# Activations of an expert pass turned two passes ahead, loads reordered, and result stores issued from ScalarE

## What was changed

- `rows_turn` and `split_rows` of piece m + 2 (before: m + 1) are done in pass m; that of piece 1 moves into the last attention unit. `load_rows(2)` is issued ahead of `load_parts(3)`, and each later `load_rows` is one piece further ahead.
- `first(m, 1)` comes after the attention values that are still to be done in pass 0.
- The chain of the last 512 tokens begins in pass 2 instead of pass 1; from `x2_turn` on it stays where it was.
- The weights of the last two passes are loaded after the 5th and the 8th gather (before: both after the 8th).
- The three stores of the gathered blocks are issued by ScalarE (before: GpSimd, the first one between the 16th and the 17th gather).

```diff
@@ -135,7 +135,7 @@
                    (_first[NG + 2] + 3, _first[NG + 2] + 4, *(_first[NG + 3] + k for k in (2, 3, 4, 5, 6)))))
         _last = ("choose", "rank")
     else:
-        _when = (N_STEPS + k for k in (1, 2, 3, 4, 5, 6, 7, 7, 8, 9, 10, 10, 11, 11, 12, 13, 14))
+        _when = (N_STEPS + k for k in (2, 3, 4, 5, 6, 7, 7, 8, 8, 9, 10, 10, 11, 11, 12, 13, 14))
         _last = ("gates", "gates_turn", "b2_add")
     for _n, _what in zip(_when, (*NORM_PARTS * ("normalise",), "project", "norm_2", "root_2", "root_2_end", "norm_2x", "x2_turn",
                                  "logits", "route", "shares", "top", *_last)):
@@ -143,6 +143,7 @@
 for _k in range(PLAN_PARTS):
     at_step(FIRST_STEP[-2] + 3 + _k, "plan", _k)
 at_step(FIRST_STEP[-1] + 6, "rows_turn", 0)
+at_step(FIRST_STEP[-1] + 9, "rows_turn", 1)
 at_step(N_STEPS + 11, "x_split", NB - 1)
 for _b in range(NB - 1):
     at_step(N_STEPS + N_SORTED + (6, 8, 9)[_b], "gather", _b)
@@ -151,6 +152,7 @@
     if _t + 2 >= N_SORTED:
         at_step(N_STEPS + _t + 2, "piece_turn", _t)
 LAST_SIDE = max(SIDE)
+LATE_PARTS = {(0, 1, 0): N_PASS - 2, (0, 1, 3): N_PASS - 1}
 
 
 MISC_USERS = ("q_operand", "small_weights", "expert_weights", "project", "x2_turn", "logits", "rank", "gates_turn",
@@ -162,8 +164,8 @@
     for n in range(LAST_SIDE + 1):
         yield from (w for w in SIDE.get(n, ()) if w[0] in MISC_USERS)
         m = n - N_STEPS
-        if 0 < m + 1 < N_SORTED and m >= 0:
-            yield "rows_turn", m + 1
+        if 0 <= m < N_SORTED - 2:
+            yield "rows_turn", m + 2
         if 2 <= m < N_SORTED:
             yield "piece_turn", m - 2
 
@@ -540,12 +542,6 @@
                 else:
                     nc.gpsimd.dma_start(to, w_dram[P * (t - N_SORTED):P * (t - N_SORTED) + P, :]).then_inc(parts_in[t % W_BUFS], 16)
 
-            def send_out(b):
-                pool.wait_ge(out_ready, b + 1)
-                tiles = slice(TB * b, TB * b + TB)
-                nc.gpsimd.dma_start(out.rearrange("a (i p) d -> p (a i) d", p=P)[:, tiles, :], x_sb[:, tiles, :]
-                                    ).then_inc(out_sent, 16)
-
             def load_rows(t):
 
                 pool.wait_ge(misc_filled, MISC_USE["rows_turn", t - 2] if t >= 2 else MISC_USE["q_operand", len(UNITS) - 1])
@@ -571,10 +567,12 @@
             load_rows(0)
             load_rows(1)
             for t in range(W_BUFS):
+                if t == W_BUFS - 1:
+                    load_rows(2)
                 load_parts(t)
             for m in range(N_SORTED):
-                if m + 2 < N_SORTED:
-                    load_rows(m + 2)
+                if m + 3 < N_SORTED:
+                    load_rows(m + 3)
                 if m >= 1:
                     load_parts(m + 3)
             for t in range(N_SORTED + 3, N_PASS - 2):
@@ -588,14 +586,8 @@
                         nc.gpsimd.indirect_dma_start(y_got[:, b, k, i, :], None, y_sorted,
                                                      bass.IndirectOffsetOnAxis(y_index[:, b, k, i:i + 1].bitcast(U32), 0)
                                                      ).then_inc(y_fetched[b], 16)
-                if b == 0:
-                    load_parts(N_PASS - 2)
-                    load_parts(N_PASS - 1)
-                if b == 1:
-                    send_out(0)
-            send_out(1)
-            send_out(2)
-            pool.wait_ge(out_sent, 16 * (NB - 1))
+                        if (b, k, i) in LATE_PARTS:
+                            load_parts(LATE_PARTS[b, k, i])
 
         @block.scalar
         def _(act):
@@ -698,6 +690,13 @@
                         act.wait_ge(ring_drained, s + 1)
                         fs = slice(2 * half, 2 * half + 2)
                         nc.scalar.copy(h_hi[:, m % 2, fs, :], h_sb[:, m % 2, fs, :]).then_inc(h_high, 1)
+
+            for b in range(NB - 1):
+                act.wait_ge(out_ready, b + 1)
+                tiles = slice(TB * b, TB * b + TB)
+                nc.scalar.dma_start(out.rearrange("a (i p) d -> p (a i) d", p=P)[:, tiles, :], x_sb[:, tiles, :]
+                                    ).then_inc(out_sent, 16)
+            act.wait_ge(out_sent, 16 * (NB - 1))
 
         @block.vector
         def _(dve):
@@ -1206,8 +1205,8 @@
                     dve.wait_ge(y_ready, gated)
                 for what, a in sorted(SIDE.get(n, ()), key=lambda w: (w[0] == "o_copy") == (n < N_STEPS)):
                     side(what, a)
-                if 0 <= m < N_SORTED - 1:
-                    split_rows(m + 1)
+                if 0 <= m < N_SORTED - 2:
+                    split_rows(m + 2)
                 if 0 <= m < N_PASS:
                     h_rest(m, 0)
 
@@ -1460,8 +1459,6 @@
                     first(m, 0)
                 for what, a in SIDE.get(n, ()):
                     side(what, a)
-                if 0 <= m < N_PASS:
-                    first(m, 1)
                 if n == 0:
                     weights(7, EARLY_W)
                 if n < N_STEPS:
@@ -1471,8 +1468,10 @@
                     keep_warm(3)
                 for done in values_at(n):
                     values(done)
-                if 0 <= m < N_SORTED - 1:
-                    side("rows_turn", m + 1)
+                if 0 <= m < N_PASS:
+                    first(m, 1)
+                if 0 <= m < N_SORTED - 2:
+                    side("rows_turn", m + 2)
                 if 0 <= m - EXPERT_LAG < N_PASS:
                     second(m - EXPERT_LAG)
                 if 2 <= m < N_SORTED:
```

## The program it belongs to

```python
x = x + attention(layernorm(x))            # 16 heads of 8, chunked causal mask with lookahead
xn = layernorm(x)
probs = softmax(xn @ gate_w.T)             # 8 experts
p, idx = top_k(probs, 2)
h = gelu(xn @ w1[:, e].T + b1[e])          # 512 wide, for the two experts e of each token
y = h @ w2[:, e].T + b2[e]
out = x + sum(p * y)
```

## Baseline

| What | Value |
|---|---|
| time, median of 3 runs | 513.0 us |
| profiled execution: its own time, its span | 512.29 us, 510.6 us |
| TensorE matmul busy over the span | 436.1 us (85%) |
| ScalarE busy over the span | 404.7 us (79%) |
| TensorE busy in 370 to 420 us | 50.0 of 50 us |
| TensorE busy in 340 to 360 us | 16.3 of 20 us |
| TensorE busy in 470 to 480 us | 5.92 of 10 us |
| granted clock in 350 to 360, 360 to 370, 370 to 380 us | 0.96, 0.87, 1.00 |
| the 24 indirect gathers on GpSimd (L588): busy, idle before them | 29.4 us, 7.3 us |
| first gather begins, last gather ends | 456.24 us, 494.68 us |
| last result DMA issues: GpSimd, SyncE | 498.89 us, 499.23 us |

### One profiled run, no edit

One profiled execution on the slowest core, in us unless ns is written; L12 is line 12 of the kernel. 1 busy time (PEld: TensorE's weight loads), 2 busy tenths in 40 slices (PEclk: granted clock), 3 DMA queues, 4 the chain that ended last, 5 costly groups with the idle time before them and its releaser, 6 DMA issues.

```text
span 510.6 us, 8600 instructions
## 1 busy us (share of the span) xinstructions
PE 436.1 (85%) x3223; PEld 212.8 (42%) x3223; DVE 292.8 (57%) x727; ACT 404.7 (79%) x499; POOL 145.7 (29%) x152
## 2 busy tenths in 40 slices
PE   1975889879999999899999999997999998899750
PEld 1875222223222323222122212225788886687630
DVE  6798694676534554522475542115778869556571
ACT  1468879878999989999989999998687788678420
POOL 6111000210060000058891432012233420028760
PEclk9998999999999999999999999999899999999895
DMA  7505911000010200014453021604576775764611
GB/s 196 172 22 182 401 39 20 6 8 12 12 54 1 72 6 7 10 35 156 195 227 115 24 71 51 208 6 129 157 246 217 240 242 198 241 226 124 239 57 41
DMA packets 24729, 59.53 MB, mean 117 GB/s; under 512 B 3512, under 2 KB 11112, under 8 KB 20848
## 3 DMA queue, kind: packets, MB, share of 16 engines
q0 software_dynamic: 6992, 37.75, 21.9%
q1 hardware_dynamic: 14480, 14.67, 9.9%
q10 hardware_dynamic: 3216, 6.55, 3.5%
HBM read 35.88 MB, written 20.99 MB: 111 GB/s over the span
## 4 chain that ended last, share of the span: by engine, by line
PE 32%; ACT 27%; issue 13%; POOL 6%; DVE 5%; DMA 0%; ACTq 0%; DVEq 0%; POOLq 0%
ACT probs L673 25%; PE pv L1415 8%; PE ring L1437 7%; PE pv L1453 6%; POOL y_got L588 6%; PE ring L1398 4%; PE misc L1217 3%; DVE probs L1186 1%; PE misc L1307 1%; PE misc L1316 1%; DMA y_got<-y_sorted,y_index 0%; ACT h_sb L695 0%; DVE h_lo L1175 0%; POOL w_parts L541 0%; ACT h_hi L700 0%
## 5 line engine op out<-in xcount | busy, mean ns | idle before, releaser
L673 ACT ACTIVATE probs<-ring 128x1024 f32<-128x1024 f32 (+10 forms) x316 | 270.4, 1024 | 21.7 <-PE ring L1398 20.9
L1415 PE MATMUL pv<-probs,v_op 128*32 128x512 f32 (+11 forms) x1376 | 158.6, 533 | 9.5 <-DVE probs L1186 8.3
L1398 PE MATMUL ring<-q_op,k_op 64*128 64x512 bf16 (+11 forms) x688 | 107.2, 348 | 13.6 <-ACT probs L673 6.5
L1186 DVE TENSOR_TENSOR probs<-probs,mask 128x400 f32<-128x400 f32 (+11 forms) x76 | 46.2, 629 | 73.3 <-ACT probs L673 73.0
L1398 PEld LDWEIGHTS ring<-q_op,k_op 64*128 64x128 bf16 x688 | 27.0, 93 | 143.4 <-ACT probs L673 123.6
L1175 DVE TENSOR_TENSOR h_lo<-h_sb,h_hi 128x1024 fp32r<-128x1024 f32 x42 | 51.1, 1219 | 17.5 <-ACT h_hi L700 17.5
L513 POOL DMA_INDIRECT x_sorted<-xn,slots x24 | 24.6, 1025 | 123.5 <-DVE slots L1075 117.1
L1453 PE MATMUL pv<-h_hi,w_parts 128*128 128x512 f32 x160 | 53.8, 397 | 0.0
L1415 PEld LDWEIGHTS pv<-probs,v_op 128*32 128x32 f32 x1376 | 27.9, 108 | 53.7 <-issue 38.0
L700 ACT CAST h_hi<-h_sb 128x1024 fp32r<-128x1024 f32 x42 | 44.1, 1050 | 1.3
L695 ACT ACTIVATE h_sb<-ring,b_of 128x512 f32<-128x512 f32 x52 | 32.9, 683 | 14.6 <-PE ring L1437 13.3
(11 more groups left out here) (199 smaller groups left out, 479.9 us busy)
## 6 DMA issues: line engine op xcount, KB each, us to landing
w_dram<-w_out POOLq DMA_DIRECT2D x8, 1024.0 KB, 4.2
w_parts<-w_dram POOLq DMA_DIRECT2D x8, 1024.0 KB, 5.4
x_sorted<-o_sb ACTq DMA_DIRECT2D x1, 6400.0 KB, 22.5
raw<-in_L_ffn_w_dram SPq DMA_DIRECT2D x16, 256.0 KB, 4.4
y_sorted<-y_rows SPq DMA_DIRECT2D x13, 256.0 KB, 5.6
sums<-o_sb SPq DMA_DIRECT2D x128, 16.0 KB
xnT<-gates_dram SPq DMA_DIRECT2D x8, 256.0 KB, 3.6
x_sb<-_attn_hidden_states_dram SPq DMA_DIRECT2D x4, 256.0 KB, 3.6
```

What stands on the lines that cost most here:

```text
L673: nc.scalar.activation(to, of, ACT.Exp).then_inc(ring_drained, 1)
L1186: nc.vector.tensor_tensor(p_cols, p_cols, mask[:, kt:kt + 1, m0:m0 + c1 - c0].to_broadcast([P, G, c1 - c0]), ALU.min).then_inc(masked, 1)
L1398: ins = nc.tensor.matmul(to, k_op[rows, 2 * g + c, P * kt:P * kt + P], q_op[rows, u % 2, c, c0:QB], start=True, stop=True, tile_position=( ...
L1415: ins = nc.tensor.matmul(pv[32 * k:32 * k + 32, c0:QB], v_op[:, kt, col:col + 32], probs[:, n % 3, k, c0:QB], start=(kt == 0), stop=(kt == ...
```

## On the chip

Change in run time: -3.1%.

The kernel with the change takes 496.18 us (median of 4 runs, 496.01 to 498.65) against 512.6 us for the kernel before in the same comparison (median of 4, 511.61 to 514.02). The ratio is 0.9689, 95% interval 0.965 to 0.9728: 16.4 us less. The forecast was 505.9 us, with a range from 503.0 to 510.0 us, so the gain was more than twice as large as forecast.

A forecast was written before the change was run, and what follows sets the result against it. From 343 us the prediction saw TensorE's expert passes, then GpSimd's 24 gathers, as the bound. 513.0 less 6.0 us before 455 us and 1.1 us after gave 505.9 us, 8 times in 10 between 503.0 and 510.0 us.

The forecast's parts named there:

- the last store by ScalarE instead of GpSimd: At the kernel's end: moving the last store off GpSimd gains nothing, because SyncE's store is issued last.
- The passes, forecast at 6.0 us: Expert passes before 455 us: TensorE's shorter waits move the gathers and the end earlier, together 6.0 us.
- The two waits of 1.76 and 1.82 us for a split: Passes 1 and 2: TensorE's waits for VectorE's split both go with the split a pass earlier, 3.6 us.
- For pass 11: Pass 11: a result's turn waits 2.0 us for a split; `h_lo` stays behind VectorE's routing work, so 1.2 us gained.
- The 0.4 us for the turn that moves into attention: One turn moves from the passes into attention, where ScalarE is the limit: 0.4 us gained.
- The 0.8 us for a recovered clock: The `first` behind the second wait took 4.30 us against 2.75 later; less idle time returns about half the 1.55 us.
- That TensorE's gain before the gathers moves the end by the same amount: Before 455 us: gathers wait for pass 18's weights, whose issue waits for TensorE, so its gains move the end equally.
- The store between the gathers: Among GpSimd's gathers after 455 us: removing the store saves 0.83 us and 0.3 us of issue gap, 1.1 us.
- The 4.1 us wait for weights: Before pass 19: TensorE's 4.1 us wait disappears but counts for nothing, since the gathers end later than TensorE.
- The strongest way to the other side: Waits before 455 us move to `h_lo` or `misc`, gathers grow 5.9 us: 517.8 us; chance of any slower kernel 0.03.

## Looking back

### Why the prediction was right in its direction and wrong in its size

**The main cause.** About half of the measured gain is that GpSimd, which no longer issues the result stores or waits for their landing, is done with its last gather. Every engine ends with a DRAIN and then waits for the others. GpSimd's DRAIN ended 7.4 to 7.8 us after its last action in all eight profiled kernels, and every other engine's ended within 0.2 us of that engine's last action. In the kernel before GpSimd's DRAIN took 7.66 us and ended at 510.32 us, all other engines were through at 502.70 us, and the last byte had moved 8.4 us ahead of the end. In the kernel after GpSimd and SyncE were through together, at 494.25 and 494.26 us. With the stores moved to ScalarE alone, the kernel took 504.28 us against 514.05 us of the kernel before on that chip. With all else of the change and the stores left on GpSimd, it also took 504.28 us against 514.05 us, where the full change took 496.18 us against 512.6 us. And one wait of GpSimd for VectorE, added to the kernel after, raised the time to 500.65 us, with no DMA added. The other half of the gain is in the expert passes, as forecast. Each half alone measured 9.8 us, together more than the 16.4 us of the whole; each of these figures is uncertain by some 2.5 us, so the shares given here are those of the traces.

**The step that failed: "the last store by ScalarE instead of GpSimd: nothing either, SyncE's store is issued last."** The order of issue was right (498.89 us for GpSimd's store, 499.23 us for SyncE's) and said nothing of the end. The step compared the two stores and never asked what filled the 11.3 us from the last issue to the end of the span, though the two stores landed in 3.6 and 3.3 us. The rest was GpSimd's DRAIN. The stretch from the last gather to the end of the span went from 15.9 to 7.7 us: 8.2 us, where the forecast had 0. Of these 7.6 us are the time by which GpSimd's DRAIN ended after all others in the kernel before.

**The passes, forecast at 6.0 us: right, with two of its terms wrong.** The trace shows 7.2 us. The two waits of 1.76 and 1.82 us for a split went, as forecast at 3.6 us. For pass 11 1.2 us were forecast, because `h_lo` was to keep part of the wait; the whole wait of 2.0 us went, and the lead of TensorE grew by 2.2 us there. The 0.4 us for the turn that moves into attention can't be told apart in the traces. The 0.8 us for a recovered clock had a wrong reason: with both waits left in place (the kernel with only the stores moved) the same `first` took 3.01 us at a granted clock of 1.00, so the 4.30 us at 0.87 in the profile before was that execution's own, and 1.3 of the 7.2 us with it. (The 2.75 us that the forecast compared with were of a `first` with no wait ahead; behind a wait it takes 3.0 us at full clock.) Against the kernel with only the stores moved, the passes of the six kernels with the early turns are 5.6 to 6.4 us shorter (111.3 us against 105.7 to 104.8 us from the first expert matmul to the first gather). Which of the early turn, the earlier request of rows and the chain that begins a pass later did how much of it was not tried apart.

**That TensorE's gain before the gathers moves the end by the same amount: right.** The first gather follows the weights of pass 18 by 0.3 us in both kernels, 7.1 us earlier, and everything behind it came with it.

**The store between the gathers, forecast at 1.1 us: wrong, it is worth nothing.** Without it the gathers took 38.3 us in place of 38.4 us in the kernel before, and with it put back 37.6 us in place of 37.7 us in the kernel after. The gathers took back what the store gave: their own busy time was 30.1 us without the store and 29.4 us with it in the kernel before, 29.5 us without and 28.5 us with it in the kernel after. A gather is stretched when it meets certain instructions of VectorE (below), and the store only shifts which gathers meet them.

**The 4.1 us wait for weights, forecast to count for nothing: nearly right.** Put back alone, it stood in the trace with 4.0 us and the kernel took 496.92 us against 496.18 us; the span from the first to the end of the last gather grew by 0.7 us. That is all it moved, since the gathers had the slack for it: VectorE sat idle for the last gathered block for 6.88 us in the kernel after and still for 2.00 us with the wait put back, where TensorE's last matmul ended at 488.0 us and the last gather at 487.46 us.

**The strongest way to the other side**, that the waits change their name and the gathers grow by a fifth: it did not come about. The only new wait of TensorE is 0.5 us, and the gathers' busy time is 29.5 us after 29.4 us.

### What to carry to other kernels

Compare the end of the last DMA packet with the end of the span before costing anything at the tail. If several microseconds are silent, read the records of each engine's last DRAIN: the span ends with the latest of them. Here GpSimd's came 7.4 to 7.8 us after its last action, so take from GpSimd's end what another engine can do, waits too, not only issues, until another engine's DRAIN is the latest. A queue of instructions that is stretched where it meets another engine does not have to get shorter by the time of an instruction taken out of it. And before a low granted clock in one profile goes into a sum, it should be seen in a second execution.

### What the runs showed of the hardware

GpSimd's DRAIN ended 7.4 to 7.8 us after its last action, whether that was an indirect gather (7.4 us), the issue of a store (7.5 us), the landing of a store of its own (7.8 us) or of ScalarE's, or a plain wait for VectorE (7.6 us both). For the other engines there is no such time: the DRAIN of SyncE took 7 ns in every kernel and ended 0.15 us after its wait for the store, ScalarE's ended within 0.2 us of its last action, and those of VectorE and TensorE ended within 0.1 us of their last instruction. Why GpSimd's takes so long the profile doesn't show, and whether it does in a kernel in which GpSimd issues no DMA at all was not tried. The Trainium skill (Runtime: NRT & Kernel Launch, section "The ~15µs preamble/postamble breakdown") puts a barrier of about 1.5 us behind a kernel in which all engines are waited for. The traces agree in that the engines wait for the last of them, though in these the span ended only 0.21 to 0.23 us after the latest DRAIN; whether that is the same barrier no run shows.

GpSimd's gathers take 0.94 us alone and up to 2.0 us when they meet `tensor_tensor` instructions of VectorE. The timeline of the kernel after shows one such meeting:

```profile
459.60 1.22 DVE L1174 TENSOR_TENSOR h_lo<-h_sb,h_hi 128x1024 fp32r<-128x1024 f32 x1
459.76 1.87 POOL L586 DMA_INDIRECT y_got<-y_sorted,y_index  x1 [0.31 <-issue]
460.73 0.68 DVE L1204 TENSOR_TENSOR o_sb<-o_sb,norm 128x512 f32<-128x512 f32 x1
```

The gather begins behind the first of two VectorE instructions that run back to back and ends at 461.63 us, 0.2 us after the second one; the gathers beside a VectorE at rest took 0.94 us each. The Trainium skill (SBUF — State Buffer, section "Who interferes with whom") says that `tensor_tensor` with both inputs in SBUF contends with GpSimd's reads; the trace agrees, with 1.87 us against 0.94 us. Not every instruction of VectorE does it: beside the additions of a gathered block, which are `scalar_tensor_tensor`, a gather of the same kernel took no longer than alone.

```profile
466.89 2.32 DVE L1082 SCALAR_TENSOR_TENSOR x_sb<-y_got,top_all,x_sb 128x128 f32<-128x128 f32 x8
467.37 0.94 POOL L586 DMA_INDIRECT y_got<-y_sorted,y_index  x1 [0.30 <-issue]
```
